# A feed-forward, attention, feed-forward kernel: order of a few TensorE products, loads and stores in its attention part

### What is the reference?

```python
x = x + 0.5 * ffn(layernorm(x))          # three cycles of a small gated network
x = x + attention(layernorm(x))
x = x + 0.5 * ffn(layernorm(x))

# attention: 16 heads of 16 channels, 24 random features each
q_prime, q_ls = features(q, proj, is_query=True)    # exp(log_feat - stab) + 1e-4, stab per token
k_prime, k_ls = features(k, proj, is_query=False)   # stab: maximum over tokens and features
kv = cumsum(k_prime[..., :, None] * v[..., None, :])
global_out = einsum(q_prime, kv)
mask = 0 for keys in (i - 128 .. i), -10000 elsewhere
g_scores = q_prime @ k_prime * SCALE + mask;  global_qk = where(g_scores <= 0, 0, g_scores)
l_scores = q @ k * SCALE + mask
# log_norm joins logsumexp(l_scores) with the log of the features' remaining sum
local_score = softmax(l_scores - log_norm) - global_qk * g_prime_scale
out = local_score @ v + global_out * g_prime_scale
return out @ out_w.T + out_b
```

### Which lines change?

In the last projection stage the store of the log features goes ahead of the stores of the queries' low parts, and a copy of the norm products (`g_base`) goes ahead of the last maximum. In attention, the load of block 0's log features is issued by ScalarE and not by SyncE, and at step 0 the values' products come before the first query scores. In every step the first half of the weighted features is split: one group of heads (`gi` 0) stays where it was, and the other (`gi` 1), a fourth of the block's weighted features, is put between the turning of the older block's context and its output product.

```diff
--- before.py
+++ after.py
@@ -902,7 +902,7 @@
                     split_stored = [S(f"split_stored{i}") for i in range(2)]
                     log_product, log_kept, log_max = S("log_product"), S("log_kept"), S("log_max")
                     log_stored = [S(f"log_stored{i}") for i in range(2)]
-                    norm_product, chain, spread = S("norm_product"), S("chain"), S("spread")
+                    norm_product, norm_kept, chain, spread = S("norm_product"), S("norm_kept"), S("chain"), S("spread")
                     stage = {}
 
                     def k32(n):
@@ -950,15 +950,21 @@
                         for n in range(STAGES):
                             jobs = ((k_high_ready, 0, k_dram, (0,)), (k_low_ready, 1, k_dram, (1,)),
                                     (q_high_ready, 2, q_dram[0], (0, 1)), (q_low_ready, 3, q_dram[1], (0, 1)))
+                            def store_logs():
+                                sp.wait_ge(log_kept, (n + 1) * GROUPS)
+                                sp.dma_start(log_k[n, :, :, :], logs_of(n)).then_inc(log_stored[n % 2], 16)
+
                             for ready, part, dst, dups in jobs:
+                                if n == STAGES - 1 and part == 3:
+                                    store_logs()
                                 sp.wait_ge(ready, n + 1)
                                 for dup in dups:
                                     for q in range(2):
                                         sp.dma_start(dst[n, :, dup, :, q, :, :].rearrange("r d i t -> d r (i t)"),
                                                      split[q * P // 2:(q + 1) * P // 2, n % 2, part, :, :]
                                                      .rearrange("p i t -> p (i t)")).then_inc(split_stored[n % 2], 16)
-                            sp.wait_ge(log_kept, (n + 1) * GROUPS)
-                            sp.dma_start(log_k[n, :, :, :], logs_of(n)).then_inc(log_stored[n % 2], 16)
+                            if n < STAGES - 1:
+                                store_logs()
                         for par in range(2):
                             sp.wait_ge(split_stored[par], 16 * 12 * (STAGES // 2))
                             sp.wait_ge(log_stored[par], 16 * (STAGES // 2))
@@ -1272,6 +1278,8 @@
                                     reciprocals(dve, n + 3 - TILES_B)
                                 normalise(dve, n + 2)
                             maxima(n, 0)
+                        dve.wait_ge(norm_product, STAGES)
+                        nc.vector.tensor_copy(g_base[:, :, :].rearrange("p n h -> p (n h)"), norm_bank()).then_inc(norm_kept, 1)
                         maxima(STAGES - 1, 1)
 
                         steps = [0]
@@ -1298,9 +1306,7 @@
                             nc.vector.tensor_scalar(neg_kmax[:, b * BLK_B:(b + 1) * BLK_B, :],
                                                     km[:, b:b + 1, :].broadcast_to([P, BLK_B, GROUPS]), -1.0, None,
                                                     ALU.mult)
-                        dve.wait_ge(norm_product, STAGES)
-                        nc.vector.tensor_copy(g_base[:, :, :].rearrange("p n h -> p (n h)"), norm_bank()).then_inc(chain, 1)
-                        dve.wait_ge(chain, steps[0] + 1)
+                        dve.wait_ge(norm_kept, 1)
                         dve.wait_ge(spread, 1)
                         for b in range(BATCH):
                             blks = slice(b * BLK_B, (b + 1) * BLK_B)
@@ -1511,9 +1517,9 @@
                                     tile, tokens = n // BLK_T, slice(n % BLK_T * P, (n % BLK_T + 1) * P)
                                     sp.dma_start(log_blk[:, :, :], log_k[tile, :, :, tokens]).then_inc(log_loaded, 16)
 
-                                for n in range(2):
-                                    load_logs(n)
-                                    load_queries_keys(n)
+                                load_queries_keys(0)
+                                load_queries_keys(1)
+                                load_logs(1)
                                 for n in range(NBLK):
                                     sp.wait_ge(max_rows_ready, n + 1)
                                     sp.dma_start(stair_r[0:1, :, :, :], max_rows[:, :].unsqueeze(1).broadcast_to([HEADS, 2, P]))\
@@ -1660,8 +1666,8 @@
                                                                  skip_group_check=True)
                                     m.then_inc(state_read, 1)
 
-                                def weighted(n, half, bank, weights, done, started):
-                                    for gi in range(GS):
+                                def weighted(n, half, bank, weights, done, started, share=range(GS)):
+                                    for gi in share:
                                         g = GS * half + gi
                                         for side in sides(n):
                                             at = (n - side) % RING
@@ -1673,11 +1679,12 @@
                                                                      start=(not started and side == 0),
                                                                      stop=(side == sides(n)[-1]),
                                                                      skip_group_check=True)
-                                    m.then_inc(done, 1)
-
-                                def weighted_features(n, half):
+                                    if share[-1] == GS - 1:
+                                        m.then_inc(done, 1)
+
+                                def weighted_features(n, half, share=range(GS)):
                                     pe.wait_ge(f_ready, GROUPS * n + 2 * half + 2)
-                                    weighted(n, half, ps_global, feats, global_done, has_state(n))
+                                    weighted(n, half, ps_global, feats, global_done, has_state(n), share)
 
                                 def weighted_probs(n, half):
                                     pe.wait_ge(p_ready, GROUPS * n + 2 * half + 2)
@@ -1752,8 +1759,11 @@
 
                                 for s in range(NBLK + 1):
                                     now, before, older = s <= LAST, s - 1, s - 2
+                                    if s == 0:
+                                        values(s)
                                     if now:
                                         query_scores(s, 0)
+                                    if now and s > 0:
                                         values(s)
                                     if before >= 0:
                                         state_part(before)
@@ -1771,7 +1781,7 @@
                                         turn_sums(older, SUM_PAIR)
                                     if before >= 0:
                                         weighted_probs(before, 0)
-                                        weighted_features(before, 0)
+                                        weighted_features(before, 0, range(0, 1))
                                     if now:
                                         query_scores(s, 2)
                                     if before >= 0:
@@ -1782,6 +1792,9 @@
                                     if older >= 0:
                                         pe.wait_ge(p_ready, GROUPS * before + 3)
                                         turn_context(older, OUT_PAIR)
+                                    if before >= 0:
+                                        weighted_features(before, 0, range(1, GS))
+                                    if older >= 0:
                                         output_product(older, OUT_PAIR)
                                     if now:
                                         turn_features(s)
@@ -1884,6 +1897,7 @@
                                     act.wait_ge(global_done, 2 * (n + 1))
                                     nc.scalar.activation(sums[:, 1, :], ps_global[:, :], ACT.Copy).then_inc(global_kept, 1)
 
+                                act.dma_start(log_blk[:, :, :], log_k[0, :, :, 0:P]).then_inc(log_loaded, 16)
                                 key_exponentials(0)
                                 high_key_features(0)
```

### Where does the old version spend its time?

How to read it: one execution, slowest core, us unless ns; L and a number is a source line. 1 busy time by engine, 2 the same in 40 slices (tenths; PEclk the granted TensorE clock), 3 DMA queues, 4 the chain that set the end, 5 groups by cost and what they waited for, 6 DMA issues and landing times. The chain is left out here.

```text
span 1167.8 us, 39643 instructions
## 1 busy us (share of the span) xinstructions
PE 1039.3 (89%) x17006; PEld 682.6 (58%) x17006; DVE 738.6 (63%) x1705; ACT 669.0 (57%) x1321; POOL 172.9 (15%) x193
## 2 busy tenths in 40 slices
PE   4999978999769999999999999999999996999983
PEld 2454434444337777777777677777777774454441
DVE  5386896875535656666565656566666655078586
ACT  4676867654335455454545454545545453696786
POOL 2200000222231212121211221121212110000000
PEclk9999978888868999999999999999999998999987
DMA  6000000444521111111111111111111100000112
GB/s 224 1 1 1 1 1 19 166 177 174 186 69 39 35 32 43 26 49 26 45 30 40 34 46 29 40 35 31 44 26 49 26 4 2 0 1 1 36 38 72
DMA packets 87005, 55.47 MB, mean 48 GB/s; under 512 B 54704, under 2 KB 79280, under 8 KB 85680
## 3 DMA queue, kind: packets, MB, share of 16 engines
q1 hardware_dynamic: 86832, 52.95, 15.0%
HBM read 27.50 MB, written 25.17 MB: 45 GB/s over the span
## 5 line engine op out<-in xcount | busy, mean ns | idle before, releaser
L1977 DVE TENSOR_TENSOR feats<-pair,gmask 128x1024 f32<-128x1024 f32 x120 | 147.0, 1225 | 146.9 <-PE pair L1643 146.9
L1861 ACT ACTIVATE probs<-pair 128x1024 f32<-128x1024 f32 x120 | 122.1, 1018 | 158.7 <-PE pair L1719 158.0
L1957 DVE TENSOR_REDUCE neg_max<-pair 128x4 bf16<-128x640 f32 (+1 forms) x128 | 103.8, 811 | 51.8 <-PE pair L1595 39.6
L360 PE MATMUL ffn_ps<-ffn_act,packed 128*128 128x512 f32 x192 | 101.7, 654 | 0.0
L1476 POOL TENSOR_TENSOR qf_low<-qf,qf_high 128x512 f16<-128x512 f32 x32 | 37.3, 1167 | 390.3 <-ACT qf_high L1846 390.3
L322 PE MATMUL ffn_ps<-xn_ch,packed 128*128 128x512 f32 x192 | 93.0, 608 | 0.0
L1643 PE MATMUL pair<-qf_high,kf_high 32*128 32x128 f16 x992 | 90.3, 215 | 1.7 <-DVE v_ext L1928 1.1
L1643 PE MATMUL pair<-qf_high,kf_low 32*128 32x128 f16 x992 | 90.0, 215 | 0.0
L1643 PE MATMUL pair<-qf_low,kf_high 32*128 32x128 f16 x992 | 90.0, 215 | 0.0
L1670 PE MATMUL ps_local<-probs,v_ext 128*32 128x128 f32 x1984 | 68.3, 278 | 9.4 <-ACT probs L1861 7.7
L1719 PE MATMUL pair<-q_high,k_mix 32*128 32x128 f16 x992 | 70.6, 217 | 0.0
(11 more groups left out here) (256 smaller groups left out, 2445.5 us busy)
## 6 DMA issues: line engine op xcount, KB each, us to landing
log_blk<-log_k SPq DMA_DIRECT2D x32, 256.0 KB, 3.0
x_tok<-L_attn_x_dram SPq DMA_DIRECT2D x8, 512.0 KB, 8.4
k_strips<-qk_split SPq DMA_DIRECT2D x32, 128.0 KB, 2.3
q_strips_high<-qk_split SPq DMA_DIRECT2D x32, 128.0 KB, 2.3
q_strips_low<-qk_split SPq DMA_DIRECT2D x32, 128.0 KB, 2.3
log_k<-ffn_yz SPq DMA_DIRECT2D x4, 1024.0 KB, 3.9
log_k<-ffn_y_next SPq DMA_DIRECT2D x4, 1024.0 KB, 4.2
k_mix<-k_strips SPq DMA_DIRECT2D x32, 128.0 KB, 3.0
```

What stands on the lines that cost most here:

```text
L360: nc.tensor.matmul(ps2[:, :], w2[:, k, :], act1[:, k, :], start=(k == 0), stop=(k == MCH - 1)).then_inc(l2_done, 1)
L1861: nc.scalar.activation(probs[:, g, :, :, :].rearrange("p h s q -> p (h s q)"), src.rearrange("p h s q -> p (h s q)"), ACT.Exp)\
L1957: nc.vector.tensor_reduce(neg_max[:, GS * half:GS * (half + 1), ROWS * rows:ROWS * (rows + 1)] .rearrange("p g b -> p b g"), pairs[Q_PAIR[ ...
L1977: m = nc.vector.tensor_tensor(feats[:, g, :, :, :].rearrange("p h s q -> p h (s q)"), src.rearrange("p h s q -> p h (s q)"), flat(gmask[:, ...
```

### How fast was the old version?

| | before |
|---|---|
| time, median of 3 runs | 1167.67 us (1163.69 to 1170.62) |
| profiled execution | 1169.5 us, span 1167.8 us |
| TensorE matmul busy | 1039.3 us (89%) |
| VectorE busy | 738.6 us (63%) |
| ScalarE busy | 669.0 us (57%) |
| GpSimd busy | 172.9 us (15%) |
| TensorE busy in 400 to 600 us of the span | 189.47 us of 200, granted clock 1.00 |
| TensorE busy in 300 to 340 us of the span | 24.82 us of 40, granted clock 0.71 |

### Did it help?

The kernel now needs 1.4% less time.

The changed kernel takes 1149.64 us (median of 4 runs, 1147.3 to 1153.93) against 1169.14 us for the kernel before beside it: a ratio of 0.986, 95% interval 0.982 to 0.990. Two more comparisons of the same pair gave 0.988 (0.984 to 0.992) and 0.991 (0.987 to 0.996); over all runs of the study the medians are 1152.0 us (13 runs) and 1166.2 us (45 runs), 14 us apart.

What follows compares the result with a forecast made beforehand. The prediction took TensorE to set the pace of the attention blocks, its idle time nearly all short waits. It summed 9.5 us from the steps and 3.3 us from the start to about 13 us, so 1155 us, range 1148 to 1163.

Steps and rivals of the forecast that it cites:

- The gain of a step, 0.3 us: Attention step: moved products fill the output product's wait; third key scores, held by VectorE's context product, start 0.3 us earlier.
- the 0.5 us forecast: Ahead of the gap in a step: moving eight of sixteen small products lets everything from third query scores come 0.5 us earlier.
- The number of steps: Attention blocks: the gain of a step counted over 31 steps, 9 to 10 us, 14 at most.
- The start, 3.3 us: End of projections and start of attention: log store order, log load's queue and earlier values, together 3 to 3.5 us.
- Storing the log features ahead of the four low query stores: End of the projections: should end the wait for the next block's queue about 1 us sooner.
- Moving the log load to ScalarE's queue: Start of attention: takes the log load's 0.58 us of issue from ahead of the keys.
- Values ahead of the first query scores: Step 0: values, possible at about 329.5, waited until 331.64; gain 2.2 us, less what other waits return.
- The way to a slower kernel: Attention steps: gap not really filled, exponentials' wait grows, split adds 0.2 us switching a step; about 1171 us, chance 0.03 slower.

### Why was the prediction right, and where it was off?

The main cause is the one forecast: eight of the small fp32 products of the weighted features now fill TensorE's wait of 0.47 us a step between the turning of the older block's context and its output product. A usual step fell from 20.25 to 19.95 us, and from the first to the last output product the attention blocks fell from 612.6 to 604.1 us, 8.5 us. With the split alone put into the kernel before, it took 1157.2 us against 1165.7, also 8.5 us, ratio 0.993 (0.990 to 0.995).

**The gain of a step, 0.3 us.** The prediction took 0.3 us and not the 0.47 us of the wait, because VectorE's context product would hold the third key scores (those of the third quarter of the heads). This was right: those scores began 0.33 us earlier in the step, 0.06 us behind the end of that product, and the output product 0.29 us earlier. With that chain cut short (VectorE multiplying 4 of 16 heads in the product ahead of it) the scores came 0.43 us earlier than in the kernel before, and the step fell from 19.95 to 19.84 us. So the moved work is worth 0.43 us ahead of the gap and not the 0.5 us forecast: all sixteen products took 0.99 us to the start of the next product, and the eight left behind take 0.55 us. The chain keeps back 0.10 us of it. A further 0.03 us goes behind the scores, where the prediction saw nothing: the moved products take slightly longer than the wait that they fill, and from the turned context to the output product it was 0.91 us and is 0.94 us. The waits view counts the wait for VectorE's product once in 22 steps; the end of one instruction beside the start of the next shows it.

**The number of steps.** Thirty-one times 0.3 us was taken as 9 to 10 us; 8.5 us came back, since the last two steps, of 18.5 and 11 us, gained nothing, and single others little (one took 20.17 us).

**The start, 3.3 us.** This term was mis-sized: from the last small product of the projections to the values of step 1 the kernel now takes 18.1 us, against 20.0 and 20.3 us, so 2.0 us on average. With the start's changes alone the kernel took 1164.1 us against 1165.7, ratio 0.999 (0.997 to 1.001). Two parts fell short:

- Storing the log features ahead of the four low query stores was to end the wait between the blocks 1 us sooner. Only 0.5 us came (from that product to the first instruction of the next block it was 4.17 us and is 3.65): the query stores now come last, landing 3.1 us behind the start of that product where the log store lands 1.2 us behind it. They begin 0.8 us later against that product, behind the log store and 0.47 us in which SyncE waits for the log store's data, and the issue of the four takes 3.47 us, not 2.53 us.
- Moving the log load to ScalarE's queue was to bring keys and queries 0.58 us sooner. The issues did come sooner: that of the last of the three loads of keys and queries (`q_low`) ended 2.78 us after the block began and not 3.34 us, although it took 1.47 us where the others took about 0.6. But the first query scores, which wait for this load to land, still started 5.68 us after the block began, before as after (5.64 to 5.85 us in all eight profiles). So the 0.56 us was lost between the end of the issue and the landing; why is not shown. The Trainium skill, in "DMA: Bandwidth & Descriptors", section "Issuing engines are not separate DMA queues", says that issuing from several engines saves only the time of issue; the trace agrees, and here not even that reached the end.

Values ahead of the first query scores did work, for 1.3 us on average of the 2.2 us at most that were forecast: from the first reduction to the values of step 1 it took 9.4 and 8.9 us in two profiles before, and takes 7.7 to 8.1 us in three after.

**The rest of the measured difference.** Steps and start give 8.5 + 2.0 = 10.5 us. The medians differ by 14 us over all runs, by 19.5, 16 and 13 us in the three comparisons. That 14 us lies so near the 13 us forecast is in part luck, since 3.5 us of it belong to none of the forecast's terms. What lies beyond 10.5 us is in stretches where TensorE's granted clock changes between executions of one kernel. Averages of two profiles before and three after differ by -0.4 us ahead of the start, by -3.5 us from step 1 to the first output product and by +2.3 us behind attention. Whether the -3.5 us belong to the change stays open: the changed kernel had 27.1, 30.1 and 27.1 us there, and 27.1 us with the chain on VectorE cut short; the kernel before had 31.7 and 31.5 us, the split alone 29.5 us and the start alone 33.0 us.

**The way to a slower kernel** was a gap left open, because the wait for the exponentials grows, and 0.2 us a step for switching between the two halves. It did not come. The two halves take 0.62 and 0.65 us against 1.06 us in one, but of the difference only some 0.05 us ahead of the gap (0.55 us against half of 0.99) and the 0.03 us in it lengthen the step; the rest lies in time in which TensorE would have waited. The wait for the exponentials did not grow (0.19 us before the turned context, before as after).

### What carries over to other kernels?

Fill a short wait of the engine that sets the pace with work that nobody needs soon, but count the gain from where that work came from: what follows it there moves up only as far as its own slowest operand. Look for that operand in the timeline, where an end lies within a tenth of a microsecond of the next start; the list of waits can miss it. With several executions that differ by 1%, compare stretches between fixed landmarks, not the spans of two profiles.

### What was not expected of the hardware?

One kernel reached the same instruction at 310.4 and at 317.9 us in two executions, by another course of the granted clock in the part ahead of it (it goes between 0.5 and 1.0, that is 1.2 and 2.4 GHz, and averaged 0.92 in the first and 0.89 in the second). Runs of the changed kernel spread from 1147.3 us, with a mean granted clock of 0.954, to 1161.9 us, with 0.938. The Trainium skill, in "TensorE: Matmul & The Clock Gate", Part 1, says that the length of the slow phase at the start of a kernel varies from run to run and puts its cost under 1% of a usual kernel's span. These traces show such a variation too, but at many changes of the clock, and the spread of the runs here is 1.3%.

The third load that SyncE issued at the start of attention took 1.2 to 1.6 us to issue in all eight profiles, whichever load it was (`q_high` before, `q_low` after), and the loads around it about 0.6 us. Its cause is not shown.
